# A graph layer on one core: six VectorE operations per sort stage, paired scatters and a reordered prologue

**Profiler page.** How to read it: one execution, slowest core, us unless ns; L and a number is a source line. 1 busy time by engine, 2 the same in 40 slices (tenths; PEclk the granted TensorE clock), 3 DMA queues, 4 the chain that set the end, 5 groups by cost and what they waited for, 6 DMA issues and landing times. The chain is left out here.

```text
span 9030.9 us, 126307 instructions
## 1 busy us (share of the span) xinstructions
PE 7206.2 (80%) x26004; PEld 3682.6 (41%) x26004; DVE 8145.9 (90%) x13369; ACT 6206.5 (69%) x11880; POOL 6874.0 (76%) x4252
## 2 busy tenths in 40 slices
PE   7933388888888888888888888888888888888886
PEld 4721144444444444444444444444444444444443
DVE  7889499999999999999999999999999999999996
ACT  3510277777777777777777777777777777777775
POOL 4623478888888888888888888888788888888885
PEclk8755699999999999999999999999999999999998
DMA  7222355555555555555555555555555555555553
GB/s 288 72 22 25 69 153 155 151 153 153 149 153 154 150 153 149 153 151 153 152 149 153 151 153 152 149 153 151 151 152 149 154 150 151 148 150 157 148 154 90
DMA packets 674961, 1292.35 MB, mean 143 GB/s; under 512 B 97886, under 2 KB 112243, under 8 KB 674064
## 3 DMA queue, kind: packets, MB, share of 16 engines
q1 hardware_dynamic: 584296, 1086.78, 41.5%
q0 software_dynamic: 79968, 193.14, 8.6%
q10 hardware_dynamic: 9800, 2.99, 0.1%
HBM read 1057.38 MB, written 225.79 MB: 142 GB/s over the span
## 5 line engine op out<-in xcount | busy, mean ns | idle before, releaser
L1092 POOL TENSOR_TENSOR DB<-DXR,BB 128x1024 f32<-128x1024 f32 x1568 | 3671.8, 2360 | 928.8 <-DMA DXR<-dx_rows 819.0
L1557 DVE TENSOR_TENSOR_SCAN HS<-PSA,last_h,DB 128x512 f32<-128x512 f32 x3136 | 3862.7, 1277 | 372.0 <-ACT PSA L1237 159.6
L1237 ACT ACTIVATE PSA<-DTR,a_rep 128x512 f32<-128x512 f32 x3136 | 2109.9, 688 | 1017.1 <-DVE HS L1557 951.4
L1567 DVE TENSOR_TENSOR GS<-HS,CC 128x1024 f32<-128x1024 f32 x1568 | 1908.9, 1217 | 0.9
L1483 PE MATMUL PSW<-HAT,ff_w 128*128 128x512 f32 x1568 | 809.0, 657 | 66.5 <-ACT F L1381 57.0
L1405 PE MATMUL PSY<-GS,sel_y 128*32 128x512 f32 x6272 | 805.9, 624 | 48.2 <-issue 26.5
L1504 PE MATMUL PSW<-ident,H 128*128 128x128 f32 x784 | 192.4, 427 | 683.9 <-ACT RS L1290 612.0
L1510 PE MATMUL PSW<-H0T,in_w 128*128 128x512 f32 x1568 | 727.8, 607 | 8.3 <-ACT H0T L1299 6.8
L1498 PE MATMUL PSW<-ff_w,F 128*128 128x256 f32 x3136 | 709.3, 379 | 0.0
L1516 PE MATMUL PSW<-XCP,conv_d 128*128 128x512 f32 x1568 | 689.3, 592 | 0.0
L1498 PEld LDWEIGHTS PSW<-ff_w,F 128*128 128x128 f32 x3136 | 580.9, 190 | 70.8
(11 more groups left out here) (219 smaller groups left out, 14230.3 us busy)
## 6 DMA issues: line engine op xcount, KB each, us to landing
DTR<-dt_rows SPq DMA_DIRECT2D x1568, 256.0 KB, 3.7
DXR<-dx_rows SPq DMA_DIRECT2D x1568, 256.0 KB, 4.8
agg_table<-zeros SPq DMA_DIRECT2D x98, 520.0 KB
dt_rows<-DT SPq DMA_DIRECT2D x196, 256.0 KB, 3.1
dx_rows<-DTX SPq DMA_DIRECT2D x196, 256.0 KB, 3.4
BB<-bc_rows SPq DMA_DIRECT2D x196, 256.0 KB, 4.5
CC<-bc_rows SPq DMA_DIRECT2D x196, 256.0 KB, 5.2
X<-in_x,idx POOLq DMA_INDIRECT x392
```

Source lines behind the costliest of these rows:

```text
L1092: c_pool.done(nc.gpsimd.tensor_tensor(DB[:, db_at(m1, s1), :, :], DXR[:, s1 % LDR, :].unsqueeze(1).broadcast_to([P, QN, CH]), BB[:, m1 % 2 ...
L1237: c_act.done(nc.scalar.activation(PSA[:, q, :], DTR[:, s1 % LDR, :], ACT.Exp, scale=a_rep[:, q, group(s1):group(s1) + 1]), f"a{q}_{s1}")
L1557: c_dve.done(nc.vector.tensor_tensor_scan(HS[:, q, :], PSA[:, q, :], DB[:, db_at(m, s), q, :], last_h[:, group(s), q:q + 1], ALU.mult, ALU ...
L1567: c_dve.done(nc.vector.tensor_tensor(GS[:, gs_at(m, s), :, :], HS[:, :, :], CC[:, m % 2, :, :], ALU.mult), f"g{s}")
```

**Timings so far.**

- median of three executions: 9037.28 us (9018.91 to 9041.68)
- the profiled execution's own time: 9032.77 us
- its span: 9030.9 us
- busy: PE, DVE, ACT, POOL: 80%, 90%, 69%, 76%
- DVE busy by stretch, 500 to 900 us: 91% to 96%
- DVE busy, 900 to 1000 us and 1000 to 1100 us: 45% and 34%
- granted clock, 200 to 400 us: 0.76 to 0.80
- granted clock, 500 to 1000 us: 0.50 to 0.52

**Task.**

```python
h = jnp.maximum(_layernorm(x, axis=-1), 0.0)
...
proj = (x @ gat_w.T).reshape(n, NH, FOUT)
s_src = jnp.sum(proj * gat_a_src, -1)
s_tgt = jnp.sum(proj * gat_a_tgt, -1)
e = jax.nn.leaky_relu(s_src[src] + s_tgt[tgt], 0.2)
exp_e = jnp.exp(e - jnp.max(e))
denom = jax.ops.segment_sum(exp_e, tgt, num_segments=n)
attn = exp_e / (denom[tgt] + 1e-16)
agg = jax.ops.segment_sum(proj[src] * attn[:, :, None], tgt, num_segments=n)
...
deg = jax.ops.segment_sum(jnp.ones((src.shape[0],), x.dtype), src, num_segments=n)
perm = jnp.argsort(deg + deg_noise, stable=True)
inv = jnp.argsort(perm)
y = _mamba(x[perm], ...)
h_attn = _layer_norm(x + y[inv], ln_global_g, ln_global_b)
gate = jax.nn.sigmoid(h_local @ wl.T + h_attn @ wg.T)
h = gate * h_local + (1.0 - gate) * h_attn
ff = jax.nn.relu(h @ ff1_w.T + ff1_b) @ ff2_w.T + ff2_b
return _layer_norm(h + ff, ln2_g, ln2_b)
```

**Change tried.**

- A sort stage on VectorE has six operations in place of nine. The three comparisons are summed by three bfloat16 matmuls against an identity in PSUM (`ps_W`), ScalarE turns the sum into the mask by a Relu with bias -1, and ScalarE copies the index plane.
- The target logits stand in four more columns of the wide projection matmul.
- In B the two scatters of a round are in flight together; the matmul sums equal targets of both tiles. ScalarE makes the broadcast targets and the scatter rows. The sort stages are spread over all 49 rounds.
- Zeros are issued once the weights have landed, about half at once and the rest one per round of A.
- The decay rates are loaded by 16 transfers of whole rows in place of 32, then masked and summed on VectorE.
- Constants are made in another order, the histogram waits for the sources alone, and some fills are moved or dropped at the seam.

```diff
--- before.py
+++ after.py
...
-            same = s1("same", [P, 2, P])
-            junk = s1("junk", [P, 2, P])
-            cnt = s1("cnt", [P, 2])
-            gap = s1("gap", [P, 2])
-            pick = s1("pick", [P, 2])
+            same = s1("same", [P, 3, P])
+            junk = s1("junk", [P, 3, P])
+            twin = s1("twin", [P, 2])
+            gap = s1("gap", [P, ET])
             eidx = s1("eidx", [P, 2, 2], I32)
-            ev = s1("ev", [P, 2, AW])
-            esum = s1("esum", [P, 2, AW])
+            esum = s1("esum", [P, 2, 2, AW])
...
-            cmp_ge = s1("cmp_ge", [P, 2, CH // 2])
-            cmp_le = s1("cmp_le", [P, CH // 2])
-            cmp_w = s1("cmp_w", [P, CH // 2])
-            swap = s1("swap", [P, CH // 2], I32)
+            cmp_ge = s1("cmp_ge", [P, 2, CH // 2], BF16)
+            cmp_gt = s1("cmp_gt", [P, CH // 2], BF16)
+            swap = s1("swap", [P, CH // 2])
...
+            zeros_first = table_dmas - NE
...
-                        add("stage", k, 1 << (j - ROW_BITS), 9)
+                        add("stage", k, 1 << (j - ROW_BITS), 6)
...
+            SHARE = 2
+            in_b, given = [], NE
+            for i in range(NE):
+                n, left = min(SHARE, len(pieces) - given), SHARE * (NE - 1 - i)
+                if n == SHARE and any(s["kind"] == "turn" for s in pieces[given + n - 1]) \
+                        and len(pieces) - given - (n - 1) <= left:
+                    n -= 1
+                in_b.append(pieces[given:given + n])
+                given += n
...
-                sp.wait_ge(s_const, C_DST)
-                for tile, name in ((src_i, "src"), (dst_i, "dst")):
+                for name, tile, made, landed in (("src", src_i, C_SRC, s_src), ("dst", dst_i, C_DST, s_dst)):
+                    sp.wait_ge(s_const, made)
...
-                for i in range(0, table_len, zero_len):
-                    m = min(zero_len, table_len - i)
-                    sp.dma_start(table[:, i:i + m], zeros[:, 0:m]).then_inc(s_table, 16)
+                sp.wait_ge(s_const, C_ZERO)
+                sp.wait_ge(s_weights, 16 * N_LOADS)
+                for n in range(table_dmas):
+                    if n >= zeros_first:
+                        ea_act.wait(sp, n - zeros_first, "relu1")
+                    o = n * zero_len
+                    m = min(zero_len, table_len - o)
+                    sp.dma_start(table[:, o:o + m], zeros[:, 0:m]).then_inc(s_table, 16)
...
                 for i in range(NE):
+                    eb_act.wait(pool, i, "sum1")
+                    if i:
+                        pool.wait_ge(s_scat[(i - 1) % 2], ((i - 1) // 2 + 1) * 32)
+                    alone(pool)
                     for b in range(2):
-                        eb_act.wait(pool, i, f"sum{b}")
-                        eb_dve.wait(pool, i, "idx")
-
-                        if i + b:
-                            pool.wait_ge(s_scat[1 - b], (i + b) * 16)
-                        alone(pool)
                         nc.gpsimd.indirect_dma_start(
-                            agg, bass.IndirectOffsetOnAxis(eidx[:, i % 2, b:b + 1], 0), esum[:, b, :], None,
-                            bounds_check=NPAD - 1, oob_is_err=True, compute_op=ALU.add).then_inc(s_scat[b], 16)
-                for b in range(2):
-                    pool.wait_ge(s_scat[b], 16 * NE)
+                            agg, bass.IndirectOffsetOnAxis(eidx[:, i % 2, b:b + 1], 0), esum[:, i % 2, b, :], None,
+                            bounds_check=NPAD - 1, oob_is_err=True, compute_op=ALU.add).then_inc(s_scat[i % 2], 16)
...
-                by_state = a["A_log"].rearrange("(j d) (q n) -> d n j q", d=16, n=8)
+                by_row = a["A_log"].rearrange("(j d) s -> d j s", d=16)
                 for d in range(16):
-                    for q in range(2):
-                        act.dma_start(a_rep[8 * d:8 * d + 8, q, :], by_state[d, :, :, q]).then_inc(s_weights, 16)
-                act.wait_ge(s_weights, 16 * N_LOADS)
-
-                nc.scalar.activation(a_rep[:, :, :], a_rep[:, :, :], ACT.Exp).then_inc(s_prep_act, 1)
-                act.wait_ge(s_prep_act, 1)
-                nc.scalar.mul(a_rep[:, :, :], a_rep[:, :, :], -1.0).then_inc(s_prep_act, 1)
+                    act.dma_start(a_raw[8 * d:8 * d + 8, :, :].rearrange("p (j q) n -> p j (q n)", q=2),
+                                  by_row[d:d + 1, :, :].broadcast_to([8, 16, NS])).then_inc(s_weights, 16)
...
+                def sort(piece, between=None):
+
+                    nonlocal swaps
+                    for s in piece:
+                        if s["kind"] == "turn":
+                            turn_index(s)
+                        if s["kind"] == "stage":
+                            swaps += 1
+                            if turned:
+                                act.wait_ge(s_turn_act, turned)
+                            act.wait_ge(s_sort, SORT0 + s["begin"])
+                            nc.scalar.copy(KI[:, 1 - s["cur"], 1, :], KI[:, s["cur"], 1, :]).then_inc(s_moved, 1)
+                            if between:
+                                between()
+                            act.wait_ge(s_vote, swaps)
+                            nc.scalar.activation(swap[:, :], ps_W[:, 0:CH // 2], ACT.Relu, bias=minus1_c[:, :])\
+                              .then_inc(s_swap, 1)
...
-                    for piece in sorted_in_a(i):
-                        for s in piece:
-                            if s["kind"] == "turn":
-                                turn_index(s)
+                    sort(sorted_in_a(i), (lambda: proj_out(i - 1)) if i else None)
                     ea_dve.wait(act, i, "nmr")
...
+                def spread(i):
+
+                    eb_pe_t.wait(act, i - 1, "dT")
+                    for b in range(2):
+                        t = i * 2 + b
+                        last = nc.scalar.activation(dcb[:, b, :], zeros[:, 0:P], ACT.Identity, bias=dst_f[:, t:t + 1])
+                    eb_act_t.done(last, "dcb")
+
+                def sums(i):
+                    if i > 1:
+                        act.wait_ge(s_scat[i % 2], i // 2 * 32)
+                    eb_dve.wait(act, i, "twin1")
+                    for b in range(2):
+                        t = i * 2 + b
+                        last = nc.scalar.activation(eidx[:, i % 2, b:b + 1], gap[:, t:t + 1], ACT.Identity,
+                                                    scale=twin[:, b:b + 1], bias=dst_f[:, t:t + 1])
+                    eb_act.done(last, "idx")
                     for b in range(2):
                         eb_pe.wait(act, i, f"sum{b}")
-                        if i:
-                            act.wait_ge(s_scat[b], i * 16)
-                        eb_act.done(nc.scalar.copy(esum[:, b, :], ps_M[b][:, 0:AW]), f"sum{b}")
+                        eb_act.done(nc.scalar.copy(esum[:, i % 2, b, :], ps_M[b][:, 0:AW]), f"sum{b}")
+
+                act.wait_ge(s_prep, P_GAP)
+                spread(0)
+                for i in range(NE):
+                    mine = sorted_in_b(i)
+                    for piece in mine[:1]:
+                        sort(piece, (lambda: spread(i + 1)) if i + 1 < NE else None)
+                    for piece in mine[1:]:
+                        sort(piece, lambda: sums(i))
+                    if not mine and i + 1 < NE:
+                        spread(i + 1)
+                    if len(mine) < 2:
+                        sums(i)
...
+                            votes = ps_W[:, 0:CH // 2]
+                            pe.wait_ge(s_sort, SORT0 + s["begin"] + 1)
+                            if swaps:
+                                pe.wait_ge(s_swap, swaps)
+                            nc.tensor.matmul(votes, ident_b[:, :], cmp_ge[:, 0, :], start=True, stop=False)
+                            nc.tensor.matmul(votes, ident_b[:, :], cmp_ge[:, 1, :], start=False, stop=False)
+                            pe.wait_ge(s_sort, SORT0 + s["begin"] + 2)
+                            nc.tensor.matmul(votes, ident_b[:, :], cmp_gt[:, :], start=False, stop=True)\
+                              .then_inc(s_vote, 1)
+                            swaps += 1
...
-                            nc.tensor.matmul(ps_M[b][:, 0:D], heT[:, b, 0, k, :], gat_wT[:, k, :],
-                                             start=(k == 0), stop=(k == HALVES - 1))
-                        for j in range(2):
-                            for k in range(HALVES):
-                                last = nc.tensor.matmul(ps_M[b][:, D:AW], heT[:, b, j, k, :], wa[:, k, j, :],
-                                                        start=(j == 0 and k == 0), stop=(j == 1 and k == HALVES - 1))
+                            nc.tensor.matmul(ps_M[b][:, 0:AW], heT[:, b, 0, k, :], gat_wT[:, k, :],
+                                             start=(k == 0), stop=False)
+                        for k in range(HALVES):
```

(179 more changed lines are left out.)

120 lines of the change are left out of this document (66 added, 54 removed).

**After the run.** Faster: a run takes 0.95% less time than it did.

The changed kernel takes 8947.38 us (median of 4, 8939.44 to 8954.76) against 9036.05 us before; the ratio over the executions is 0.9905, with a 95% interval of 0.9888 to 0.9922. The profiled execution has a span of 8945.5 us, 85.4 us less than before.

What follows compares the result with a forecast made beforehand. VectorE was taken to bound B while it has sort stages, the scatters its last rounds; GpSimd's gathers hold A's rounds. Start 16, A 0, B 90 and seam 6 make 112 us: 9037 - 112 = 8925 us, range 8870 to 8985.

Steps and rivals of the forecast that it cites:

- The start gives 16 us: Before A: VectorE's 10.6 us wait for the rates and the histogram's 8 us delay go; 16 us less.
- A stays as it is: Stretch A: mask ahead of activations makes the loop about 6.6 us against 6.4; fewer zeros at first; no net change.
- GpSimd's four gathers alone hold a round of A to 6.4 us: Stretch A: a round cannot get shorter than 6.4 us because of GpSimd's four gathers.
- The way to 9130 us: Slower case, 0.03: half-clock TensorE makes each mask 1.5 us later; 136 stages give back 204 us.
- Zeros out of the gathers' way help A: Stretch A: fewer zeros in the way at first help keep A's time as it is; no separate size.
- Six operations instead of nine are worth 33 us in B: Stretch B, 87 stages: three operations fewer, worth 1.0 us a stage; 48 less 15, 33 us.
- the bubble: Stretch B: the way over TensorE and ScalarE gives back 0.45 us; second masks in two-stage rounds wait about 0.4.
- Less own work on VectorE gives 15 us, and the rounds without a stage give 52: Stretch B: round's own VectorE work 2.6 to 2.0 us, worth 15; spreading stages removes the last stretch, 52 us.
- The last rounds without a stage vanish, since a pair of scatters hides under a round: End of B: five and a half rounds stepping by scatters go; a pair takes 6.5 us under a round of 9.
- 90 were counted and 100 reckoned: Stretch B as a whole: loses 100 us by its terms, but only 90 go into the sum.
- The seam gives 6 us: Between B and main part: fills of 2.66 us and about as much again go; 6 us.
- The main part is unchanged: After the first 1,010 us: the change does not act there, so its time stays; 0 us.

Runs made afterwards that it cites:

- the variant with 7999 us: Changed kernel with the 49 sort stages of A back to nine VectorE operations, ScalarE there in its old order; 8873.80 us, ratio 0.9831 to the kernel before.
- the variant with 8051 us: Changed kernel with all 136 sort stages at nine VectorE operations, everything else of the change kept; 8953.23 us, ratio 0.9915 to the kernel before.

**Why the prediction was right in its sum and where it missed.**

The forecast was 8925 us, 112 less than before; measured were 8947 us, 89 less. The time fell mainly because stretch B, the 49 rounds that sum the edges and hold most of the sort, became 105 us shorter. Two causes of that were tested by taking one away from the changed kernel. With one scatter in flight at a time, B took 58.8 us more and the kernel 9003 us; with nine VectorE operations in every sort stage, B took 33.3 us more. The sum is near because misses of both signs partly cancel, which is luck: the start, B and the seam gave 133 us, where 112 were forecast, while A, the 49 rounds that gather and project the edges, and the main part took 48 us back, where nothing was forecast. The relay is the new way of a sort stage's swap mask: VectorE compares, TensorE adds up the votes, ScalarE makes the mask. Point by point:

- **The start gives 16 us.** It gave 16.0. The histogram began at 11.5 in place of 18.9 us, and the weights had landed when it ended at 85 us.
- **A stays as it is.** This was the step that failed: A grew by 32.8 us. With the mask and the index copy back on VectorE in A alone, A took 327.3 us in place of 374.6, so the relay cost 47.3 us, and the other edits in A gained 14.5 (341.8 to 327.3). The direction of the mechanism was named (the mask stands ahead of the activations, and the next statistics wait for these), but the loop was reckoned at 6.6 us a round from a round in which the votes pass freely. Such rounds exist, some 6.5 us long, but only 10 of 48 take at most 6.6 us, and 36 take 7.1 to 9.4 (26 and 16 before). In 27 rounds TensorE reaches the votes 0.8 to 2.7 us after the comparison, because it still has the last projections, and this adds up to 32 us. With ScalarE's four activations put ahead of the mask, and its copies of the projections behind it, A took 351.8 us: 22.8 of the 47.3 us came from ScalarE's order.
- **GpSimd's four gathers alone hold a round of A to 6.4 us.** They don't: with the mask back on VectorE in A and the same gathers, rounds of 6.02 us follow each other. One of the rounds of 6.4 us before had TensorE busy for its whole length, at a granted clock of 0.50:
```profile
314.50:320.90 6.40, 6.40 (x27) 5.75 (x27) 5.62 (x21) 3.69 (x9) 5.01 (x6) 0.50 0.27 73
```
- **The way to 9130 us: TensorE at half clock stands behind its projections, and each of 136 masks comes 1.5 us later than taken.** The place in TensorE's program was right. The price was too large: A came 32.8 us above its forecast, 0.7 us for each of its 49 masks, and B had nothing of it, as the six operations gained there what was forecast. Half clock (1.2 GHz) makes it worse, since the four wide matmuls of the projections take 2.03 us then and 1.12 at full clock (2.4 GHz), but it isn't needed: 21 of the 27 late votes, and 19 of the 32 us, came at full clock.
- **Zeros out of the gathers' way help A.** With all zeros issued at once A took the same 374.6 us: spreading them has no share in the time. Whether keeping them from the weights has one was not tried by itself.
- **Six operations instead of nine are worth 33 us in B.** With nine everywhere B took 450.9 us in place of 417.6: 33.3 us. The forecast of the bubble, some 0.45 us a stage and 0.4 more for the second mask of a round, is 0.62 us a stage on average and compares with the 0.55 us that VectorE waits for each mask.
- **Less own work on VectorE gives 15 us, and the rounds without a stage give 52.** With nine operations in every stage B was still 71.8 us shorter than before (522.7 to 450.9), where these two make 67. They were not tried one by one.
- **The last rounds without a stage vanish, since a pair of scatters hides under a round.** It does: GpSimd waited for a landing 3.1 us in all of B, by the profile. What the forecast did not see is that the scatters already stood close behind VectorE through the whole of B, 4.95 us apart at the median: with one in flight a round needs two steps of 4.7 us, 9.4 us, and a two-stage round before took 9.35. Without pairing, B took 476.4 us although every stage is shorter. B as a whole lost 105 where 90 were counted and 100 reckoned.
- **The seam gives 6 us.** It gave 11.9. Before, 7.1 us passed on GpSimd, waiting for nothing that the profile shows, ahead of two small operations on constants (`cols`); they now run ahead of the first scatter, with 7.2 us of the same kind before them, and the first scatter starts 9.6 us into B in place of 8.7.
- **The main part is unchanged.** Its code in the trace is, its time is not: 8011.3 us before, 8026.6 after, and 7999.4 to 8050.6 over the variants tried, which differ in the prologue alone; the 51 us between these two gather evenly along the main part. A share of it can be seen: VectorE's unexplained idle time in the main part is 30 us in the kernel before and 31 us in the variant with 7999 us, and 38 us in the changed kernel, and the variant with 8051 us has 58 us of it on ScalarE. What decides it stays open; it was not tried.

The Trainium skill (DMA: Bandwidth & Descriptors, Anatomy of one DMA — SWDGE (gpsimd) path) says that the fixed cost of a transfer issued by GpSimd is mostly the wait for its completion and that setup is the small part; it puts the fixed cost at about 2.0 us. This case agrees that the wait is the larger part and differs in size: of a step of 4.7 us some 1.55 are the scatter's issue, and 3.1 to 3.2 us passed between its end and the next scatter that waited for it, against 0.30 us where it did not wait.

**What to carry to other kernels.**

Before work is moved from the busiest engine to others, look at what stands ahead of it in their in-order programs, and at what stands behind it: the same relay won 33 us in B, where TensorE was busy 53% and ScalarE 45% of the time, and lost 47 us in A, where they were busy 73% and 68% and the round's own work stood on both sides of the mask. Moving ScalarE's activations ahead of the mask gave back 23 us. Leaving the relay out of A gave 8874 us, the best time measured here, of which 27 us are the main part's unexplained difference. Before shortening one engine's work, look for the second limit just behind it: here the single scatter in flight, at 9.4 us a round, stood beside VectorE's 9.35.

**What the runs showed of the hardware.**

- The same main part, instruction for instruction, took from 7999 to 8051 us depending on the prologue ahead of it, while the executions of each kernel with the change, whole or in part, stayed within 16 us of each other. Four of the variants, measured side by side, span this whole range. So a change in a prologue of some 900 us can be mis-sized by tens of us, up to 51 here, from a part that it doesn't touch; the stretches tell it, the total doesn't. The mean granted clock of the main part was 0.92 in the shortest and 0.91 in the longest; which follows from which stays open. In the variant with the longest main part ScalarE shows, with no releaser in the profile:
```profile
ACT PSA L1341 <- issue: 58.0, 9, 7.7
```
- In A the mean granted clock was 0.75 before and 0.79 after the change, while TensorE was busy 89% and 73% of the stretch. The clock alone does not order the rounds: with the relay out of A, one took 6.02 us at 0.67 and one at 1.00, and with it three in a row took 7.15, 6.49 and 8.72 us at 1.00, 0.74 and 0.70. The Trainium skill (TensorE: Matmul & The Clock Gate, Part 1: The HAM clock gate) says that the clock has only two levels, 1.2 and 2.4 GHz, and follows how busy the array was; the trace agrees on the levels: its records between 290 and 345 us hold only 0.50 and 1.00, before and after.
